# Late loads on ScalarE's queue, and products of zeros in TensorE's waits, in an eight-core transformer block

## Chip, cores and metric

One Trainium2 chip, all 8 cores. The metric is the device time of the slowest core in microseconds (us). Two cores work on each of the 4 sequences, each on half of its query tiles.

## What is computed

Three layers over x of shape (4, 1024, 128), each with its own layer norm in front:

```python
x = x + 0.5 * ffn(layernorm(x))        # layer 0
x = x + attn(layernorm(x))             # layer 1
x = x + 0.5 * ffn(layernorm(x))        # layer 2

def attn(x):   # 16 heads of 8, keys and values of 4 heads repeated, ALiBi slopes added, all keys seen
    a = softmax(q @ k.T * 8 ** -0.5 + slope * rel)
    return (a @ v) @ Wo

def ffn(x):    # itself a block: causal attention, then 4 experts of which each token takes 2
    h = rms(x, n1_w); q, k = rms(h @ wq.T, qn_w), rms(h @ wk.T, kn_w); v = h @ wv.T
    x = x + zero_first_32((causal_softmax(q @ k.T * 8 ** -0.5) @ v) @ wo.T)
    y = rms(x, n2_w)
    w = top2_normalised(softmax(y @ gate_w.T))
    return x + zero_first_32(sum(w[e] * expert[e](y) for e in range(4)))   # gelu and silu experts
```

## The kernel before

Each core holds a sequence's 8 tiles of 128 tokens. Each layer has three kinds of work. **Preparation** (`p_...` steps), in chunks of two tiles: statistics and norm (VectorE and GpSimd), a transpose (`p_turn`), the products for queries, keys (`p_qk`) and values (`p_v`), in the ffn layers the norm of each head (`p_square`, `p_sum`, `p_root` with ScalarE's square root, `p_spread`), then a cut of queries and keys into three bf16 parts (`p_split`, ScalarE and GpSimd in turn). Six DMAs (`p_store`, line 1511) write the parts of a chunk to a scratch tensor in HBM and four (`stack`, line 1529) read them back in another arrangement, into QS and KS, where 48 rows of each half are the parts of a head. The 16 rows below hold masks, ALiBi terms and the row maxima; they are loaded at the start (`keys..`, `rows..`, set 0 for layers 0 and 2, set 1 for layer 1). **Attention**, in units of query and key tiles and groups of 4 heads: `max` steps (products at line 855, masks at line 858, maxima by VectorE at line 1146), `split` and `turn` to bring the maxima into the stack (a small DMA, line 1542), `score` steps (line 878, exponential on ScalarE at line 1029), `values` steps (eight products of line 899 for a unit with two query tiles), `evac` and `out`. **Output and experts** (`m_...` steps): the turn of the attention output, its product with wo (line 969), the experts' first products (line 1000), activations (line 1114) and last products (line 1010). The last chunk of layer 2 is one tile of 128 tokens, and its steps depend on each other in a chain.

The order of the steps on each engine is made at build time by a planner (`plan`, line 522), from `all_steps`, which gives each step its engine, its assumed duration and what it depends on. It runs a clock of its own; where an engine is free it takes, of the steps that are ready, the one with the longest path to the end plus `URGENCY` of its kind (and `PREP_URGENCY` or `DONE_URGENCY` of its layer), less `RELUCTANCE` where ScalarE would need another function table, less `SWITCH_RELUCTANCE` where TensorE would change between `values` steps and others. `LANDING` holds the assumed time of a DMA from issue to landing. Semaphores keep the order right, whatever the real times are: each engine runs its list strictly in order and stands at a wait until it is met. Results of TensorE go through a ring of six PSUM banks (2 to 7); banks 0 and 1 hold the sums of `values`.

All DMAs are issued by SyncE (SP): 16 loads first, in the order of `LOADS` (line 288), without waits, then stores, stacks and turns in the planned order. `w_late` is the 2050 KB of weights that are first needed by the output products; `keys10` to `rows11`, 256 KB each, are first needed in layer 1. `draw` on GpSimd makes the identity and mask tiles; TensorE's first transpose needs them.

Of the kernel before, what the change touches and what calls it, by code (L numbers as in the profile page):

```python
# [8 lines left out]
BF16 = mybir.dt.bfloat16  # L9
# [7 lines left out]
P = 128  # L17
# [4 lines left out]
BANK = 512  # L22
# [16 lines left out]
LAYERS = 3  # L39
# [18 lines left out]
HROWS = 64  # L58
# [225 lines left out]
def gelus(l, c):  # L284
# [6 lines left out]
URGENCY = {'diag': -203.4,  # L291
           'draw': -165.6,
           'evac': -107.4,
           'load': 41.4,
           'm_ao': 49.8,
           'm_aturn': 125.9,
           'm_down': 21.6,
           'm_gate': 10.4,
           'm_gelu': -1.3,
           'm_logits': -38.5,  # L300
           'm_norm': 68.2,
           'm_out': 62.9,
           'm_rexp': 95.8,
           'm_rms': 30.3,
           'm_route': -97.8,
           'm_silu': 4.8,
           'm_square': 182.9,
           'm_u': 33.1,
           'm_x': 77.0,
           'm_yturn': 53.2,  # L310
           'max': -1.2,
           'ones': -104.6,
           'out': 23.5,
           'p_norm': 137.3,
           'p_qk': 10.0,
           'p_root': -171.5,
           'p_split': -212.8,
           'p_spread': 65.3,
           'p_square': -130.0,
           'p_stats': 64.4,  # L320
           'p_store': 114.8,
           'p_sum': 38.7,
           'p_turn': 39.9,
           'p_v': 14.5,
           'rescale': -149.5,
           'score': 33.4,
           'split': 71.7,
           'stack': -152.8,
           'turn': -1.6,
           'values': -10.7,  # L330
           'w_early': 36.8,
           'w_late': -91.7}
# [9 lines left out]
LANDING = {("load", "x0"): 2.0, ("load", "w_early"): 3.5, ("load", "vectors"): 3.0, ("load", "heads"): 3.0,  # L342
           ("load", "x1"): 3.0, ("load", "x2"): 3.5, ("load", "x3"): 4.0, ("load", "keys00"): 5.0, ("load", "rows00"): 6.0,
           ("load", "keys01"): 7.0, ("load", "rows01"): 8.0, ("load", "w_late"): 18.0, ("load", "keys10"): 20.0,
           ("load", "rows10"): 21.0, ("load", "keys11"): 22.0, ("load", "rows11"): 23.0, ("p_store",): 2.4, ("stack",): 2.5}
ISSUE_US = 0.65
# [14 lines left out]
def all_steps():  # L361
# [12 lines left out]
    step(("w_late",), ("v", 0.97, [("d", ("load", n)) for n in ("vectors", "w_late")]))  # L374
    late = ("v", ("w_late",))
# [3 lines left out]
    for i, (l, u, g) in enumerate(SEQ):  # L379
# [4 lines left out]
        for s in maxes:  # L384
            _, _, _, _, j, a, lo, hi = s
            n = hi - lo
            ps = {("d", ("stack", l, c)) for c in chunks_over(l, (position(l, a), 1)) + chunks_over(l, (lo // P, n // P))}
            ps = sorted(ps) + [("d", ("load", f"{k}{l % 2}{e}")) for e in range(2) for k in ("keys", "rows")]
# [133 lines left out]
def plan():  # L522
# [20 lines left out]
    def length(op):  # L543
        if op[0] == "d":
            return ops[op][0] + LANDING.get(op[1][:2], LANDING.get(op[1][:1], DMA_US))
        return ops[op][0] + SIGNAL
# [130 lines left out]
def macaron_kernel(nc, x, weights, vectors, head_of, key_rows, query_rows, out):  # L677
    ctx = ExitStack()
    with ctx:
# [13 lines left out]
        negrows = sb("negrows", [P, 2, P], BF16)  # L693
        headsum = sb("headsum", [P, H], FP32)


# [58 lines left out]
        for e in "tsvg":  # L755
            for s in order[e]:
                name = SIGNALS.get((e, s[0]), OTHERS.get(e))
# [5 lines left out]
        for name in LOADS:  # L763
            sm["d_" + name] = sem("d_" + name)
# [43 lines left out]
        def exps(l, u, g, kt):  # L808

            at, n = exps_at[l, u, g, kt], next(p[2] for p in pieces(l, u) if p[0] == kt)  # L810
            return EXPS[:, :, at:at + n * P]

        def readers_of_yt(l, c):
            return [("m_gate", l, c)] + [up(l, c, name) for name in OF_TOKENS]
# [4 lines left out]
        with nc.Block() as block:  # L819
            @block.tensor  # L820
            def _(pe):
# [193 lines left out]
            def _(act):  # L1015
# [356 lines left out]
            def _(pool):  # L1372
# [114 lines left out]
            def _(sp):  # L1487
                for s in order["d"]:
                    if s[0] == "load":
                        extra = [slice(HROWS * e + EXTRA, HROWS * (e + 1)) for e in range(2)]  # L1490
                        halves = {f"x{c}": slice(lo, lo + n) for c, (lo, n) in enumerate(PREP[0])}
                        to, source = {
                            "vectors": lambda n: (VEC[:, :], vectors), "heads": lambda n: (headsum[:, :], head_of),
                            "w_early": lambda n: (W[:, 0:WAT["gate"]], weights[:, 0:WAT["gate"]]),
                            "w_late": lambda n: (W[:, WAT["gate"]:], weights[:, WAT["gate"]:]),
                            **{f"keys{b}{e}": lambda n: (KS[extra[int(n[-1])], int(n[-2]), :], key_rows)
                               for b in range(2) for e in range(2)},
                            **{f"rows{b}{e}": lambda n: (QS[extra[int(n[-1])], int(n[-2]), :], query_rows[int(n[-2]), int(n[-1])])
                               for b in range(2) for e in range(2)},
                            **{k: lambda n: (x_tiles[:, halves[n]], x_source[:, halves[n]]) for k in halves}}[s[1]](s[1])  # L1500
                        sp.dma_start(to, source).then_inc(sm["d_" + s[1]], 16)
# [103 lines left out]
```

## Time and profile before

| | |
|---|---|
| median of 3 runs | 616.17 us (614.53 to 618.31) |
| profiled execution, its own time | 618.75 us |
| span on the slowest core (core 4) | 617.0 us |
| spans of the other cores | 607.4 (core 3) to 615.3 us |
| TensorE busy | 562.1 us (91%) |
| VectorE busy | 433.0 us (70%) |
| ScalarE busy | 410.1 us (66%) |
| GpSimd busy | 146.9 us (24%) |

The span goes from the first to the last instruction of one core; the execution's own time is longer by what lies around it. In the page's rows of 40 slices each slice is 15.4 us. PE is TensorE, DVE VectorE, ACT ScalarE, POOL GpSimd, SP SyncE; SPq is SP's queue of DMA issues, and q1 is the one row of DMA queues that the kernel's own transfers use.

### The profile page before, as it was taken

The numbers are of one execution on the slowest core, as the hardware profiler recorded it, in microseconds if no ns is written. First come the engines' busy times: TensorE is split into PE (matmuls) and PEld (weight loads), VectorE is DVE, ScalarE is ACT, GpSimd is POOL, SyncE is SP. The second block draws the span as 40 slices with busy tenths as digits, with TensorE's granted clock in tenths as the row PEclk, the third lists the DMA queues.
The fourth block names the chain that finished last, engine by engine and source line by source line (L and its number), as shares of the span: only waits on it lengthen the run. The fifth ranks groups of instructions, "written<-read, shape, count | busy, mean of one in ns | idle before, by whom it ended". The sixth has DMA issues, their size and how long they took to land.

```text
span 617.0 us, 12718 instructions; the slowest of 8 cores (607.4 to 617.0 us)
## 1 busy us (share of the span) xinstructions
PE 562.1 (91%) x4854; PEld 282.9 (46%) x4854; DVE 433.0 (70%) x1080; ACT 410.1 (66%) x766; POOL 146.9 (24%) x407
## 2 busy tenths in 40 slices
PE   3629999999999999999978999999999999999976
PEld 2417445657544544354312232244334545656755
DVE  4317697685999486886569899987796657296433
ACT  2213657857675877688864677679878978838633
POOL 7223342141413022110301011032203224411110
PEclk9555599989999997999988899999999999999998
DMA  8953220012120002100210000001220110300000
GB/s 128 215 131 105 77 78 2 1 36 70 38 71 3 1 2 57 49 2 1 67 38 2 2 2 2 2 3 33 81 62 4 41 40 3 80 2 2 12 5 5
DMA packets 26077, 23.99 MB, mean 39 GB/s; under 512 B 5728, under 2 KB 23424, under 8 KB 25728
## 3 DMA queue, kind: packets, MB, share of 16 engines
q1 hardware_dynamic: 26016, 23.18, 14.9%
q8 instruction: 38, 0.62, 0.4%
q14 instruction: 23, 0.19, 0.1%
HBM read 13.84 MB, written 8.91 MB: 37 GB/s over the span
## 4 chain that ended last, share of the span: by engine, by line
PE 66%; DVE 18%; DMA 6%; ACT 4%; POOL 2%; issue 2%; SPq 2%; POOLq 0%; DVEq 0%; ACTq 0%
PE PS L878 16%; PE PS L899 16%; DVE NM L1146 13%; PE PS L855 9%; PE PS L1000 9%; PE PS L835 4%; PE PS L858 3%; PE PS L1010 3%; DMA QS<-scratch_parts 3%; DMA scratch_parts<-PARTS 2%; ACT EXPS L1029 2%; PE PS L922 2%; PE PS L868 1%; PE PS L942 1%; DVE WS L1360 1%
## 5 line engine op out<-in xcount | busy, mean ns | idle before, releaser
L1146 DVE TENSOR_REDUCE NM<-PS 128x1 f32<-128x512 f32 (+1 forms) x544 | 314.3, 632 | 78.5 <-PE PS L855 42.8
L1029 ACT ACTIVATE EXPS<-PS 128x512 f32<-128x512 f32 x496 | 279.2, 599 | 95.9 <-PE PS L878 91.7
L878 PE MATMUL PS<-QS,KS 64*128 64x256 bf16 (+2 forms) x992 | 193.1, 280 | 7.7 <-DVE NM L1146 3.7
L855 PE MATMUL PS<-KS,QS 64*128 64x512 bf16 (+1 forms) x544 | 160.6, 382 | 18.4 <-DMA QS<-scratch_parts 15.6
L899 PE MATMUL PS<-EXPS,V 128*32 128x256 f32 (+2 forms) x1984 | 159.5, 398 | 1.8 <-ACT EXPS L1029 1.7
L878 PEld LDWEIGHTS PS<-QS,KS 64*128 64x128 bf16 x992 | 62.5, 94 | 147.8 <-issue 56.1
L855 PEld LDWEIGHTS PS<-KS,QS 64*128 64x128 bf16 x544 | 44.1, 97 | 45.2 <-issue 20.7
L899 PEld LDWEIGHTS PS<-EXPS,V 128*32 128x32 f32 x1984 | 40.9, 109 | 48.9 <-issue 35.4
L1000 PE MATMUL PS<-HID,W 128*128 128x256 f32 (+1 forms) x266 | 61.5, 374 | 0.8 <-ACT HID L1114 0.8
L1429 POOL CAST CT<-NM 128x8 bf16<-128x8 f32 (+2 forms) x44 | 8.5, 192 | 198.5 <-DVE NM L1157 98.9
L1415 POOL TENSOR_SCALAR_AFFINE_SELECT EXPS<-EXPS 128x512 f32<-128x512 f32 x48 | 30.7, 641 | 102.9 <-ACT EXPS L1029 96.5
L858 PE MATMUL PS<-negrows,rowsel 64*128 64x128 bf16 x384 | 50.3, 237 | 0.0
L1000 PEld LDWEIGHTS PS<-HID,W 128*128 128x128 f32 x266 | 44.8, 199 | 11.2 <-issue 4.7
L858 PEld LDWEIGHTS PS<-negrows,rowsel 64*128 64x128 bf16 x384 | 36.5, 105 | 12.1 <-issue 1.7
L1037 ACT ACTIVATE OT<-PS 128x256 f32<-128x256 f32 (+2 forms) x44 | 17.8, 407 | 27.3 <-PE PS L899 27.1
L1467 POOL TENSOR_TENSOR SQ<-QK,PARTS 128x256 f32<-128x256 f32 (+1 forms) x24 | 15.0, 630 | 52.3 <-ACT PARTS L1083 52.2
L1114 ACT ACTIVATE HID<-PS 128x512 f32<-128x512 f32 (+2 forms) x42 | 19.3, 505 | 11.8 <-PE PS L1000 11.5
L1029 ACT ACT_TABLE_LOAD x19 | 24.4, 1283 | 0.3
L1010 PE MATMUL PS<-W,HID 128*128 128x96 f32 x192 | 23.3, 278 | 0.5 <-ACT HID L1114 0.5
L1010 PEld LDWEIGHTS PS<-W,HID 128*128 128x128 f32 x192 | 22.0, 192 | 2.2 <-issue 1.3
L1173 DVE COPY CTS<-PS 24x256 bf16<-24x256 bf16 (+3 forms) x44 | 12.6, 286 | 14.2 <-PE PS L868 13.5
L835 PE MATMUL PS<-ident,OT 128*128 128x128 f32 x96 | 19.8, 299 | 1.2 <-ACT OT L1037 0.7
(116 smaller groups left out, 456.0 us busy)
## 6 DMA issues: line engine op xcount, KB each, us to landing
KS<-scratch_parts SPq DMA_DIRECT2D x24, 192.0 KB
scratch_parts<-PARTS SPq DMA_DIRECT2D x20, 192.0 KB, 2.1
QS<-scratch_parts SPq DMA_DIRECT2D x16, 192.0 KB
scratch_parts<-PARTS SPq DMA_DIRECT2D x20, 128.0 KB, 2.0
W<-weights SPq DMA_DIRECT2D x1, 2050.0 KB, 17.4
scratch_parts<-PARTS SPq DMA_DIRECT2D x24, 64.0 KB, 1.7
KS<-key_rows SPq DMA_DIRECT2D x4, 256.0 KB, 14.9
QS<-query_rows SPq DMA_DIRECT2D x4, 256.0 KB, 16.1
```

The costliest lines, as they stand in the source:

```text
L835: last = pe.transpose(to[:, t * P:(t + 1) * P], source(t), ident[:, :])
L855: last = pe.matmul(to[:, 0:hi - lo], head_of_stack(QS, g, l, j, a, 1), head_of_stack(KS, g, l, j, lo // P, (hi - lo) // P), start=True, st ...
L858: last = pe.matmul(to[:, at - lo:at - lo + P], rowsel[rows_of(g), k, :], negrows[rows_of(g), k, :], start=False, stop=(k == 1))
L878: last = pe.matmul(to[:, k * n * P:(k + 1) * n * P], head_of_stack(KS, g, l, j + k, kt, 1), head_of_stack(QS, g, l, j + k, lo, n), start=T ...
L899: last = pe.matmul(to[32 * j:32 * j + 32, (lo - a0) * P:na * P], V[:, l % 2, kt, VW * h:VW * h + 32], exps(l, u, g, kt)[:, j, :], start=(k ...
L1000: last = pe.matmul(to[:, k * n:(k + 1) * n], wcol(name, at, at + P), rows, start=(i == 0), stop=(i == len(src) - 1))
L1010: last = pe.matmul(to[:, e * OUTW:(e + 1) * OUTW], hidden[:, k, t * P:(t + 1) * P], wcol(f"d{e}", k * D + KEEP0, (k + 1) * D), start=(k == ...
L1029: act.activation(exps(l, u, g, kt)[:, j:j + many, :], ring_bank(s, many * n).rearrange("p (j n) -> p j n", j=many), ACT.Exp).then_inc(sm[" ...
L1037: act.activation(OT[:, i % 2, 0:UNITS[l][u][1] * P], sums_bank(l, u, g), ACT.Copy).then_inc(sm["s_evac"], 1)
L1114: act.activation(m.RAW[name][:, :, 0:n], raw, ACT.Gelu).then_inc(sm["s_gelu"], 1)
L1146: dve.tensor_reduce(NM[:, i % 2, (lo - k0 * P) // BANK, a - a0, j:j + 1], ring_bank(s, hi - lo), AXX, ALU.max, negate=True).then_inc(sm["v ...
L1415: pool.affine_select(out=square, in_=square, compare_op=ALU.is_ge, fill=0.0, base=0, pattern=[[0, 4], [1, P]], channel_multiplier=-1).then ...
```

## The change

The five late loads (`w_late`, `keys10`, `rows10`, `keys11`, `rows11`) leave SP. ScalarE issues them, as steps of its own order, behind a wait for the landing of `rows01`, the last of the early loads. TensorE multiplies a tile of zeros (`idle`, 256 bf16 columns, made by GpSimd in `draw`) by the bf16 identity into bank 0, whose contents nobody reads at these places, a fixed number of times after certain steps of the first chunk of layer 0 and the last chunk of layer 2. Nearly all weights of the planner have new values, and so the order on all engines is another.

```diff
-    "keys00", "rows00", "keys01", "rows01", "w_late", "keys10", "rows10", "keys11", "rows11"]
+    "keys00", "rows00", "keys01", "rows01"]
+LATE_LOADS = ["w_late", "keys10", "rows10", "keys11", "rows11"]
...
-           'load': 41.4,
+           'load': -175.4,
...
-           'p_stats': 64.4,
+           'p_stats': 36.7,
...
-           'w_late': -91.7}
+           'w_late': 27.7}
...
+LAST = len(DONE[LAYERS - 1]) - 1
+KEEP_BUSY = {("draw",): 14, ("p_turn", 0, 0): 2, ("p_v", 0, 0): 3, ("p_sum", 0, 0): 8, ("m_aturn", LAYERS - 1, LAST): 3,
+             ("m_ao", LAYERS - 1, LAST): 14, ("m_yturn", LAYERS - 1, LAST): 2, ("m_gelu", LAYERS - 1, LAST, "e3a"): 2,
+             ("m_gelu", LAYERS - 1, LAST, "e2b"): 4, ("m_gelu", LAYERS - 1, LAST, "e2c"): 4}
...
-RELUCTANCE = 36.0
-PREP_URGENCY = [130.6, 95.8, 9.0]
-DONE_URGENCY = [48.1, -51.3, -2.4]
-SWITCH_RELUCTANCE = 8.3
+RELUCTANCE = 71.6
+PREP_URGENCY = [144.1, 102.8, 27.2]
+DONE_URGENCY = [76.6, 45.8, 71.9]
+SWITCH_RELUCTANCE = 22.1
...
+    for name in LATE_LOADS:
+        step(("load", name), ("s", 0.1, [("d", ("load", LOADS[-1]))]))
...
+        idle = sb("idle", [P, 2 * P], BF16)
...
+                def keep_busy(s):
+
+                    for _ in range(KEEP_BUSY.get(s, 0)):
+                        pe.matmul(PS[:, 0:BANK // 4 * 2], identb[:, :], idle[:, :], start=True, stop=True)
+
+                pe_waits.wait_ge("g_draw", sm, 1)
+                keep_busy(("draw",))
+                before_this = None
                 for s in order["t"]:
+                    keep_busy(before_this)
+                    before_this = s
...
                 for s in order["s"]:
-                    if s[0] == "score":
+                    if s[0] == "load":
+                        act_waits.wait_ge("d_rows01", sm, 16)
+                        to, source = load_of(s[1])
+                        act.dma_start(to, source).then_inc(sm["d_" + s[1]], 16)
+                    elif s[0] == "score":
...
+                        pool.memset(idle[:, :], 0.0)
```

`load_of` holds the same sources and targets as the code that SP ran before.

## Rows read from the trace of the kernel before

**Rows 1.** The page, slowest core: span, busy us, clock in 40 slices.

```profile
span 617.0 us, 12718 instructions; the slowest of 8 cores (607.4 to 617.0 us)
PE 562.1 (91%) x4854; PEld 282.9 (46%) x4854; DVE 433.0 (70%) x1080; ACT 410.1 (66%) x766; POOL 146.9 (24%) x407
PEclk9555599989999997999988899999999999999998
```

**Rows 2.** Waits of TensorE, whole span: total us, times, longest.

```profile
PE PS L855 <- DMA QS<-scratch_parts: 15.6, 3, 13.4
PE PS L835 <- DVE HN L1228: 8.8, 2, 8.5
```

**Rows 3.** Chain of waits, 0 to 80 us: start us, us, what.

```profile
22.64 11.82 DMA scratch_parts<-PARTS
34.48 0.83 SPq L1529
36.76 6.14 DMA QS<-scratch_parts
```

**Rows 4.** DMA issues, 18 to 25 us: count, KB, median us to landing.

```profile
scratch_parts<-PARTS SPq DMA_DIRECT2D x2, 192.0 KB, 12.3
```

**Rows 5.** DMA issues in 100 to 300 us.

```profile
scratch_parts<-PARTS SPq DMA_DIRECT2D x7, 192.0 KB, 2.1
```

**Rows 6.** DMA issues of the whole span, the page.

```profile
W<-weights SPq DMA_DIRECT2D x1, 2050.0 KB, 17.4
```

**Rows 7.** Windows of 2 us: engines' busy us, PEclk, DMA share, GB/s last.

```profile
18.00:20.00 2.00, 2.00 (x7) 1.53 (x7) 0.87 (x2) 0.98 (x3) 0.88 (x2) 0.50 1.08 459
26.00:28.00 2.00, 1.51 (x6) 1.46 (x7) 0.81 (x2) 0.34 (x1) 0.00 (x0) 0.50 1.15 131
```

**Rows 8.** Timeline in order of time: start us, us, engine, line.

```profile
4.31 0.30 POOL L1404 TENSOR_SCALAR_AFFINE_SELECT negrows<-negrows 64x128 bf16<-64x128 bf16 x1
5.67 0.42 SPq L1501 DMA_DIRECT2D QS<-query_rows  x1
14.25 0.39 ACT L1019 ACTIVATE V<-PS 128x256 f32<-128x256 f32 x1 [0.80 <-PE PS L930]
14.65 1.28 ACT L1067 ACT_TABLE_LOAD   x1
16.62 0.63 ACT L1067 ACTIVATE SQ<-ROOT 128x512 f32<-128x512 f32 x1 [0.68 <-DVE ROOT L1238]
```

**Rows 9.** DMA issues in 4 to 6.1 us.

```profile
QS<-query_rows SPq DMA_DIRECT2D x2, 256.0 KB, 10.0
```

**Rows 10.** TensorE's timeline, last chunk: core 3, then core 4.

```profile
596.13 4.61 PE L1000 MATMUL PS<-HID,W 128*128 128x128 f32 x20 [0.79 <-ACT HID L1114]
607.58 2.76 PE L1000 MATMUL PS<-HID,W 128*128 128x128 f32 x20 [0.79 <-ACT HID L1114]
```

**Rows 11.** Core 3, mask products in 47 to 51 and 51 to 55 us.

```profile
L858 PE MATMUL PS<-negrows,rowsel 64*128 64x128 bf16 x16 | 2.1, 311 | 0.0
L858 PE MATMUL PS<-negrows,rowsel 64*128 64x128 bf16 x18 | 2.2, 216 | 0.0
```

**Rows 12.** Core 4, mask products in 67 to 71 and 71 to 75 us.

```profile
L858 PE MATMUL PS<-negrows,rowsel 64*128 64x128 bf16 x10 | 1.7, 311 | 0.0
L858 PE MATMUL PS<-negrows,rowsel 64*128 64x128 bf16 x10 | 1.4, 273 | 0.0
```

**Rows 13.** SP's timeline, fourth stack: core 4, then core 3.

```profile
80.26 0.72 SPq L1529 DMA_DIRECT2D KS<-scratch_parts  x1
72.43 0.72 SPq L1529 DMA_DIRECT2D KS<-scratch_parts  x1
```

**Rows 14.** Chain of waits, 560 to 617 us.

```profile
568.63 0.36 PE PS L899 x8
569.31 0.57 PE PS L899 x16
```

**Rows 15.** Windows, core 4, 300 to 400 us.

```profile
300.00:400.00 100.00, 90.64 (x557) 24.85 (x557) 84.31 (x168) 65.28 (x123) 8.23 (x33) 0.93 0.05 16
```

More of the change, by code:

```diff
@@ L288 @@
 LOADS = ["x0", "w_early", "vectors", "heads"] + [f"x{c}" for c in range(1, len(PREP[0]))] + [
-    "keys00", "rows00", "keys01", "rows01", "w_late", "keys10", "rows10", "keys11", "rows11"]
-URGENCY = {'diag': -203.4,
-           'draw': -165.6,
-           'evac': -107.4,
-           'load': 41.4,
[L295 to L319, printed above, removed]
-           'p_stats': 64.4,
[L321 to L331, printed above, removed]
-           'w_late': -91.7}
@@ new lines @@
+    "keys00", "rows00", "keys01", "rows01"]
+LATE_LOADS = ["w_late", "keys10", "rows10", "keys11", "rows11"]
+URGENCY = {'diag': -269.1,
+           'draw': -36.7,
+           'evac': -288.6,
+           'load': -175.4,
+           'm_ao': 101.3,
+           'm_aturn': 178.1,
+           'm_down': 38.7,
+           'm_gate': -0.9,
+           'm_gelu': 22.5,
+           'm_logits': 59.1,
+           'm_norm': 120.6,
+           'm_out': -11.4,
+           'm_rexp': 356.5,
+           'm_rms': 151.6,
+           'm_route': -188.8,
+           'm_silu': 2.5,
+           'm_square': -80.5,
+           'm_u': 59.3,
+           'm_x': 47.9,
+           'm_yturn': 194.3,
+           'max': -8.3,
+           'ones': 175.3,
+           'out': 28.8,
+           'p_norm': 119.9,
+           'p_qk': 424.1,
+           'p_root': -320.5,
+           'p_split': -225.3,
+           'p_spread': 5.8,
+           'p_square': -41.1,
+           'p_stats': 36.7,
+           'p_store': 201.5,
+           'p_sum': -24.1,
+           'p_turn': -9.8,
+           'p_v': -3.3,
+           'rescale': -198.6,
+           'score': 24.0,
+           'split': 54.0,
+           'stack': -244.6,
+           'turn': 8.8,
+           'values': 6.1,
+           'w_early': -160.3,
+           'w_late': 27.7}
@@ L343 @@
            ("load", "x1"): 3.0, ("load", "x2"): 3.5, ("load", "x3"): 4.0, ("load", "keys00"): 5.0, ("load", "rows00"): 6.0,
-           ("load", "keys01"): 7.0, ("load", "rows01"): 8.0, ("load", "w_late"): 18.0, ("load", "keys10"): 20.0,
-           ("load", "rows10"): 21.0, ("load", "keys11"): 22.0, ("load", "rows11"): 23.0, ("p_store",): 2.4, ("stack",): 2.5}
+           ("load", "keys01"): 7.0, ("load", "rows01"): 8.0, ("load", "w_late"): 16.0, ("load", "keys10"): 20.0,
+           ("load", "rows10"): 20.0, ("load", "keys11"): 20.0, ("load", "rows11"): 20.0, ("p_store",): 2.4, ("stack",): 2.5}
 ISSUE_US = 0.65
@@ L373, in all_steps @@
     step(("w_early",), ("v", 0.4, [("d", ("load", n)) for n in ("vectors", "w_early")]))
-    step(("w_late",), ("v", 0.97, [("d", ("load", n)) for n in ("vectors", "w_late")]))
+    step(("w_late",), ("v", 0.97, [("s" if n in LATE_LOADS else "d", ("load", n)) for n in ("vectors", "w_late")]))
     late = ("v", ("w_late",))
@@ L387, in all_steps @@
             ps = {("d", ("stack", l, c)) for c in chunks_over(l, (position(l, a), 1)) + chunks_over(l, (lo // P, n // P))}
-            ps = sorted(ps) + [("d", ("load", f"{k}{l % 2}{e}")) for e in range(2) for k in ("keys", "rows")]
+            ps = sorted(ps) + [("s" if l % 2 else "d", ("load", f"{k}{l % 2}{e}")) for e in range(2) for k in ("keys", "rows")]
             if part == 1:
@@ L543, in length @@
     def length(op):
-        if op[0] == "d":
+        if op[0] == "d" or op[1][0] == "load":
             return ops[op][0] + LANDING.get(op[1][:2], LANDING.get(op[1][:1], DMA_US))
@@ L762, in macaron_kernel @@
             sm[n] = sem(n)
-        for name in LOADS:
+        for name in LOADS + LATE_LOADS:
             sm["d_" + name] = sem("d_" + name)
@@ L811, in exps, with load_of @@
             return EXPS[:, :, at:at + n * P]
+        def load_of(name):
+            extra = [slice(HROWS * e + EXTRA, HROWS * (e + 1)) for e in range(2)]
+            halves = {f"x{c}": slice(lo, lo + n) for c, (lo, n) in enumerate(PREP[0])}
+            to, source = {
+                "vectors": lambda n: (VEC[:, :], vectors), "heads": lambda n: (headsum[:, :], head_of),
+                "w_early": lambda n: (W[:, 0:WAT["gate"]], weights[:, 0:WAT["gate"]]),
+                "w_late": lambda n: (W[:, WAT["gate"]:], weights[:, WAT["gate"]:]),
+                **{f"keys{b}{e}": lambda n: (KS[extra[int(n[-1])], int(n[-2]), :], key_rows)
+                   for b in range(2) for e in range(2)},
+                **{f"rows{b}{e}": lambda n: (QS[extra[int(n[-1])], int(n[-2]), :], query_rows[int(n[-2]), int(n[-1])])
+                   for b in range(2) for e in range(2)},
+                **{k: lambda n: (x_tiles[:, halves[n]], x_source[:, halves[n]]) for k in halves}}[name](name)
+            return to, source
         def readers_of_yt(l, c):
@@ L1021, in _ @@
                 for s in order["s"]:
-                    if s[0] == "score":
+                    if s[0] == "load":
+                        act_waits.wait_ge("d_rows01", sm, 16)
+                        to, source = load_of(s[1])
+                        act.dma_start(to, source).then_inc(sm["d_" + s[1]], 16)
+                    elif s[0] == "score":
                         _, l, u, g, kt, j, many = s
@@ L1489, in _ @@
                     if s[0] == "load":
[L1490 to L1500, printed above, removed]
+                        to, source = load_of(s[1])
                         sp.dma_start(to, source).then_inc(sm["d_" + s[1]], 16)
```

1 line of the change is left out of this document (added).

## The prediction

> **What bounds the kernel now.** I read the page first: TensorE is busy 562.1 of 617.0 us and its clock row stands at 5 in the second to fifth slice, 15 to 77 us [rows 1]. So the kernel is bound by TensorE, except where TensorE waits. The waits of TensorE come next: two of them are long, 8.5 us ahead of the very first transpose and 13.4 us ahead of the first product of the row maxima, which waits for the first stack [rows 2]. Both are before 43.2 us. Everything after it runs close to a busy TensorE, so what the start gives back should be kept to the end.
>
> The chain of waits says what the 13.4 us are [rows 3]: the last store of chunk 0 is issued about 22.6 us and lands after 11.82 us; then four stack reads are issued, and the last lands 6.14 us after its issue. The first number is not the price of a store. The same stores, 192 KB each, take 12.3 us in the stretch 18 to 25 us [rows 4] and 2.1 us in the stretch 100 to 300 us [rows 5]. What is ahead of them on SP's queue is w_late (2050 KB, 17.4 us to landing [rows 6]) and the four row loads of layer 1. The windows show the two kinds: 459 GB/s at 18 to 20 us, when the wide rows of w_late move, and 131 GB/s at 26 to 28 us, when the narrow key and query rows move, with the engines at full share in both [rows 7]. The waiting stores are behind about 1 MB of row loads: at 131 GB/s these are 7.8 us by themselves, most of the delay.
>
> **Part 1, late loads on ACT's queue: what it takes away.** The stores now stand behind no load on their own queue. Bounds: alone they land 2.1 us after issue [rows 5], a gain of 11.82 - 2.1 = 9.7 us; if the engines serve the late loads first all the same, 0. The late loads are not gone, and they start later (below), so stores and row loads meet. Sharing the engines evenly, 768 KB of stores take the time of about 1.5 MB at 131 to 459 GB/s [rows 7] 11.5 to 3.3 us from the first store, of which some 3.5 us are spent while the six are being issued; I take 7, so 3.5 us after the last issue, a gain of 8.3 us. The stack reads have the rest of the row loads beside them where they had stores before, so their 6.14 us stay.
>
> Here the Trainium skill bears on the choice. Its page "DMA: Bandwidth & Descriptors", section "Queues, rings and completion order", says that each DMA engine goes round between the queues that have work, a packet at a time; by that alone the stores pass the loads, near the upper end. The same page, "Issuing engines are not separate DMA queues", says that issuing from several engines saves only the issuing time; by that the gain of this part would be near 0 (rival C). No run so far has two queues of this kind at work, so the trace decides for neither.
>
> **What it adds.** ACT's new steps are ready in the planner's time at 13.5 us (eleven loads of 0.5 us, then a landing of 8.0). Until its square root ACT has nothing else to do there, so the five issues should stand right after the second V copy (14.25 us) and ahead of the square root (16.62 us) [rows 8]. The first of them waits for rows01: issued at 5.67 us [rows 8], landing 10.0 us later by the median of its pair [rows 9], so 15.7 us or later; I take 16. Five issues cost 5 x 0.42 us [rows 8] to 5 x 0.83 us [rows 3], 2.1 to 4.2 us; I take 2.5, as most of SP's load issues were at 0.42. Behind them stands the table load of 1.28 us, which was hidden at 14.65 us before [rows 8] and now comes late. The square root moves from 16.6 to 16 + 2.5 + 1.3 = 19.8 us: +3.2 us on the chain to the first stack; bounds 0 (loads planned elsewhere) and +5 (the dear issues). Waiting behind that instruction are the square root, the splits, and through them TensorE's spreads, POOL's splits and the stores; all shift by the same amount. SP loses five issues it did at 6.1 to 8.4 us, when nothing of it was due: 0.
>
> Start together: -8.3 + 3.2 = **-5 us**, from -9.5 to +5. The first stack should be in at about 38 us.
>
> **Part 2, products of zeros at the start.** 14 of them after draw, which ends at 4.6 us, later by a memset (0.25 us) [rows 8]. The nearest row for one is 20 products of 128 f32 columns in 4.61 us at the lower clock, 0.23 us each [rows 10]: 14 x 0.23 = 3.2 us, done at 8.1 us, ahead of the first transpose at 8.5 us [rows 2]. If each took 0.41 us, it would be 5.7 us and 2 us in the way; I take 0. The 2, 3 and 8 after p_turn, p_v and p_sum stand in waits for ACT, POOL or DVE and cost at most 0.7 us, which the waits hide.
>
> What are they worth? The row maxima of core 4 run at the lower clock (1.2 GHz): on core 3 the 128-column mask products take 311 ns before 51 us and 216 after [rows 11], on core 4 311 until 71 us and a mean of 273 in the next four [rows 12], so its clock comes back near 74. Both cores begin these products at the same time. At the fourth stack core 3 is ahead by 80.26 - 72.43 = 7.8 us [rows 13]. That is the price of 23 us at the lower clock, a third of the time. With the clock high from the first maximum on, another 8 us x 1/3 = 2.7 would come, 10.5 in all. But the added products all lie before 23 us, and the wait before the first maximum stays without any: about 5 to 8 us instead of 13.4. I see no reason in the trace that the clock would be high at its end; a shorter pause may help. Taken: **-2 us**, from -10.5 to +1.
>
> **Part 3, new weights of the planner.** The order of the steps changes everywhere. One term has a sign that can be read off: SWITCH_RELUCTANCE goes from 8.3 to 22.1, so TensorE changes less often between the value products and the rest. It does so 468 times in the order of before. A change has a price: eight value products alone take 0.36 us of the chain, sixteen together 0.57 us [rows 14], so a group joined to another saves 0.15 us. A fifth of some 234 runs joined would give 47 x 0.15 = 7 us, a tenth 3.5. Against it, the order may bunch the maxima where VectorE is nearly the bound: from 300 to 400 us TensorE idles 9.4 us with VectorE at 84 of 100 us [rows 15]. Taken: **-3 us**, from -8 to +9 (that idling doubled). RELUCTANCE acts on ACT's table loads, and ACT has slack over the span: 0.
>
> **Part 4, the tail.** 29 products of zeros stand in the last chunk's waits. Where the clock fell in the last chunk, 20 products take 4.61 us on core 3; where it was back, 2.76 us on core 4 [rows 10]. The products ahead of these are slow on both, but two table loads of ACT hide most of them. So 1 us on core 4, 2.5 us on a core such as 3; against that up to 0.5 us where a zero product is still running when its wait ends. Taken: **-1.5 us**, from -2.5 to +0.5.
>
> **Sum.** The profiled execution took 618.75 us, 1.75 more than its span; the median of the runs is 616.17. -5 - 2 - 3 - 1.5 = -11.5: 618.75 - 11.5 = 607.2 for the profiled execution, and by the same difference 616.17 - 11.5 = **604.7 us** for the median.
>
> **Rivals.**
> A, the forecast: 604.7 us.
> B, the clock stays or comes back early on all eight cores. For it: core 3 did it with the same instructions. Against it: core 4 needed until 74 us [rows 12], and an unfilled pause remains. Time: the clock term -10.5 instead of -2, the tail -2.5 instead of -1.5: 604.7 - 9.5 = 595.2 us. The Trainium skill, "TensorE: Matmul & The Clock Gate", section "Part 1: The HAM clock gate", says that the throttled state is the default and activity releases it, which speaks for B. The trace agrees only in part: core 4 kept the lower clock for 31 us in which its TensorE counts as busy.
> C, the bytes are the bound, not the queue: stores still wait for the row loads, and the hold-up of ACT eats what is left. For it: the engines are at full share from 18 to 28 us [rows 7]. Start 0, clock 0, order 0, tail -1.5: 614.7 us.
> D, slower: the new order bunches maxima in layer 1 in front of VectorE. The place is the stretch 300 to 400 us; TensorE's 9.4 us of idling there [rows 15] would have to grow to three times that, +18.8, to outweigh start and tail: 616.17 - 5 - 1.5 + 18.8 = 628.5 us. It decides from +12.7 us on (slower by over 1%). Against it: VectorE's own sum of work is the same, and it is busy less than TensorE over the span.
>
> **How the numbers follow.** A 0.50, B 0.19, C 0.23, D 0.08. 1% is 6.2 us and about what a measurement of this kernel tells from no change; faster means under 610.0, slower over 622.3. A counts as faster in 0.43 and within in 0.07; B is faster; C is faster in 0.08, within in 0.14, slower in 0.01; D slower. Faster 0.70, within 0.21, slower 0.09. For 8 in 10 the range goes from a little under B (its terms are not all at their ends) to a little over C: 592 to 617 us. A by itself is 599 to 611.
>
> **What would show it.** In the profile after: a second queue in the list of queues, with the W load on it; the stores of chunk 0 landing 3 to 6 us after issue, not 12; a wait of ACT for a DMA near 15 us with the five issues behind it and the square root near 20 us; first row maximum near 38 us; the mask products at 311 ns there for some time on most cores (216 at once would be B); fewer and longer groups of value products; the last L1000 group at 2.8 us on all cores. I am wrong if stores still take 12 us, if the first maximum is at 43 us or later, or if TensorE's idle time in 300 to 400 us passes 20 us.

## The result, and the profile after

The kernel after takes 625.69 us (median of 15 runs), the kernel before 617.85 us beside it (15 runs). The ratio is 1.0104, 95% interval 1.0072 to 1.0136: slower by 1%, some 6.4 us. The prediction was 604.7 us, and its range ended at 617. In some executions one die (cores 0 to 3 or 4 to 7) ends over 1% later than the other at a lower granted clock, and these are left out of every ratio and median over cores below; the profiled execution of after (621.23 us) is one of them, by its second die, so its spans are not compared with those of before, and its first 50 us are read on core 0, which belongs to the other die.

The page of after, slowest core:

```profile
span 619.5 us, 12870 instructions; the slowest of 8 cores (605.1 to 619.5 us)
PE 571.5 (92%) x4910; PEld 289.7 (47%) x4910; DVE 433.8 (70%) x1080; ACT 418.6 (68%) x772; POOL 145.7 (24%) x408
PEclk9567556999999999999599799999999999999999
...
q1 hardware_dynamic: 25744, 20.03, 12.5%
q10 hardware_dynamic: 272, 3.15, 2.3%
...
W<-weights ACTq DMA_DIRECT2D x1, 2050.0 KB, 10.7
```

There is a second queue, q10, with the late loads on it, in 272 packets of 11.6 KB on average (3.15 MB / 272); on q1 a packet has 0.8 KB (20.03 / 25744). The change does what it says. ACT is busy 8.5 us more than in [rows 1]: in the trace it loads a function table 50 times, before 44 times.

The wait that the change was to shorten, in TensorE's waits of core 0 (total us, times, longest):

```profile
PE PS L890 <- DMA QS<-scratch_parts: 14.9, 2, 13.9
```

It was 13.4 us at the longest on core 4 of before [rows 2]. The cores differ: the longest wait is 11.3 to 13.4 us over the eight cores of before and 11.6 to 14.8 in after, the median core has 12.6 and 13.7. So the wait is no shorter, and it begins later. The chain of waits of core 0 (start us, us, what):

```profile
5.66 11.07 DMA QS<-query_rows
16.76 0.38 ACTq L1060
...
18.95 0.69 ACTq L1060
19.67 1.28 ACT L1106
20.96 0.64 ACT SQ L1106
...
28.86 10.10 DMA scratch_parts<-PARTS
38.98 0.82 SPq L1559
...
41.25 6.42 DMA QS<-scratch_parts
```

In ACT's timeline the second V copy stands ahead of it, with what it waited for in brackets:

```profile
14.78 0.38 ACT L1054 ACTIVATE V<-PS 128x256 f32<-128x256 f32 x1 [0.80 <-PE PS L965]
```

Read with [rows 3] and [rows 8] this is the whole start. ACT has its V copy done at 15.16 and issues the first late load at 16.76, when rows01 has landed. Five issues (0.38, 0.44, 0.44, 0.80, 0.69) and the table load stand in front of the square root, which comes at 20.96 instead of 16.62. The last store then lands 10.1 us after its issue, where it was 11.8, so the stack is issued at 38.98 instead of 34.48, and the first row maximum of core 0 starts at 47.91, where that of core 4 of before started at 43.14. For the median of the eight cores the square root comes at 20.8 us instead of 17.2 and the first maximum at 47.5 instead of 43.1.

What did the DMA engines do while the stores waited? Queues of core 0 in the stretches 26 to 30, 30 to 33 and 33 to 36 us (packets, MB, share of the engines); the first store was issued at 23.41:

```profile
q10 hardware_dynamic: 63, 0.52, 103.3%
...
q10 hardware_dynamic: 45, 0.33, 90.1%
q1 hardware_dynamic: 43, 0.02, 8.1%
...
q1 hardware_dynamic: 1103, 0.54, 72.6%
q10 hardware_dynamic: 16, 0.05, 11.1%
```

From 26 to 30 us not one packet of the stores' queue is in the records, though SP is done with issuing the six stores at 29.41; then it gets as many packets as q10 and 8% of the engines' time; only when q10 has run dry does it get 1103 packets in 3 us. In 22 to 30 us all 139 packets are q10's.

TensorE's timeline in after, the start on core 0 and the end on core 6:

```profile
4.91 3.17 PE L866 MATMUL PS<-idle,identb 128*128 128x256 bf16 x14 [4.91 <-POOL negrows L1444]
8.34 0.69 PE L860 MATMUL PS<-ident,HN 128*128 128x128 f32 x2 [0.27 <-DVE HN L1267]
```

```profile
610.72 1.16 PE L1035 MATMUL PS<-HID,W 128*128 128x128 f32 x8 [1.69 <-ACT HID L1153]
```

The 14 zeros take 3.17 us and are out of the way before the first transpose. At the end a product takes 145 ns (1.16 us / 8), and so it does on all eight cores of after, where it was 231 on core 3 and 138 on core 4 [rows 10]; cores 5 and 7 of before were slow there as well.

The third thing is the clock. The mask products show it by their duration, as in [rows 11, 12]: 311 ns at the lower level, 216 at the higher. Here is core 4 of after in 76 to 81 and 91 to 96 us:

```profile
L893 PE MATMUL PS<-negrows,rowsel 64*128 64x128 bf16 x10 | 1.8, 311 | 0.0
...
L893 PE MATMUL PS<-negrows,rowsel 64*128 64x128 bf16 x15 | 2.0, 222 | 0.0
```

Such rows, read in stretches of 5 us on each core, give the time from which the higher level stays, read as far as 111 us; single later stretches at the lower level are left out (core 6 of after had the higher level in 51 to 61 us and lost it again). The kernels of the experiments stand in the same table:

```
start of the 5-us stretch from which the mask products stay under 300 ns (all: always)
core                              0    1    2    3    4    5    6    7
before                           71   66   66   51   71   66   71   71
after                            76   71   86   76   91   81  106   91
e1  new order alone              66   96   71   86  106   71   71   71
e2  zeros alone                  71   66   66   71   66   66   71   66
e4  old order, rows late         56   61   41   66   56   61   61   41
e8  e4 + zeros, 40 in the wait   61   56   56   56  all   61  all   56
e9  e1 + burst in the maxima     81   86   86   86   61   66   71   66
e11 new order, rows late         76   86   86   76   76   86   91   86
e10 e11 + burst in the maxima    56   71   61   66   71   61   76   66
```

### The profile page after: what moved, and what is told of

Read it like the earlier page. It is cut to its first block, busy times and chain, and to the rows that moved or that the text cites. A ratio compares the mean times of both kernels' runs of the same rounds, so it can differ in the third digit from the quotient of the medians.

```text
span 619.5 us, 12870 instructions; the slowest of 8 cores (605.1 to 619.5 us)
## 1 busy us (share of the span) xinstructions
PE 571.5 (92%) x4910; PEld 289.7 (47%) x4910; DVE 433.8 (70%) x1080; ACT 418.6 (68%) x772; POOL 145.7 (24%) x408
## 3 DMA queue, kind: packets, MB, share of 16 engines
q1 hardware_dynamic: 25744, 20.03, 12.5%
q10 hardware_dynamic: 272, 3.15, 2.3%
## 4 chain that ended last, share of the span: by engine, by line
PE 73%; DVE 12%; DMA 6%; ACT 3%; SPq 2%; issue 1%; POOL 1%; ACTq 0%; POOLq 0%; DVEq 0%
PE PS L934 19%; PE PS L913 18%; PE PS L890 11%; DVE NM L1185 9%; PE PS L1035 8%; PE PS L860 5%; PE PS L893 3%; PE PS L1045 3%; DMA QS<-scratch_parts 3%; DMA QS<-query_rows 2%; DMA scratch_parts<-PARTS 2%; PE PS L957 2%; PE PS L903 1%; ACT EXPS L1068 1%; PE PS L1004 1%
## 5 line engine op out<-in xcount | busy, mean ns | idle before, releaser
L913 PE MATMUL PS<-QS,KS 64*128 64x256 bf16 (+2 forms) x992 | 195.2, 283 | 5.7 <-DVE NM L1185 2.9
L890 PE MATMUL PS<-KS,QS 64*128 64x512 bf16 (+1 forms) x544 | 165.7, 385 | 15.3 <-DMA QS<-scratch_parts 13.5
L934 PE MATMUL PS<-EXPS,V 128*32 128x256 f32 (+2 forms) x1984 | 163.3, 407 | 1.3 <-ACT EXPS L1068 1.3
L913 PEld LDWEIGHTS PS<-QS,KS 64*128 64x128 bf16 x992 | 64.3, 95 | 142.9 <-issue 49.8
L890 PEld LDWEIGHTS PS<-KS,QS 64*128 64x128 bf16 x544 | 45.7, 97 | 39.8 <-issue 18.2
L1035 PE MATMUL PS<-HID,W 128*128 128x256 f32 (+1 forms) x266 | 57.8, 360 | 2.3 <-ACT HID L1153 2.1
L893 PE MATMUL PS<-negrows,rowsel 64*128 64x128 bf16 x384 | 53.0, 239 | 0.0
L1035 PEld LDWEIGHTS PS<-HID,W 128*128 128x128 f32 x266 | 43.6, 190 | 12.3 <-issue 4.2
L893 PEld LDWEIGHTS PS<-negrows,rowsel 64*128 64x128 bf16 x384 | 38.3, 105 | 15.2 <-issue 6.7
L1212 DVE COPY CTS<-PS 24x256 bf16<-24x256 bf16 (+3 forms) x44 | 12.6, 287 | 22.1 <-PE PS L903 21.7
L860 PE MATMUL PS<-ident,OT 128*128 128x128 f32 x96 | 21.5, 316 | 1.3 <-ACT OT L1076 0.7
```

What stands on the lines that cost most here:

```text
L890: last = pe.matmul(to[:, 0:hi - lo], head_of_stack(QS, g, l, j, a, 1), head_of_stack(KS, g, l, j, lo // P, (hi - lo) // P), start=True, st ...
L893: last = pe.matmul(to[:, at - lo:at - lo + P], rowsel[rows_of(g), k, :], negrows[rows_of(g), k, :], start=False, stop=(k == 1))
L913: last = pe.matmul(to[:, k * n * P:(k + 1) * n * P], head_of_stack(KS, g, l, j + k, kt, 1), head_of_stack(QS, g, l, j + k, lo, n), start=T ...
L934: last = pe.matmul(to[32 * j:32 * j + 32, (lo - a0) * P:na * P], V[:, l % 2, kt, VW * h:VW * h + 32], exps(l, u, g, kt)[:, j, :], start=(k ...
L1035: last = pe.matmul(to[:, k * n:(k + 1) * n], wcol(name, at, at + P), rows, start=(i == 0), stop=(i == len(src) - 1))
```

## The experiments

Each compares with the kernel before on the same chip. All edits are to the kernel after, with the parts not named undone; the memset of the zeros stays in each. A ratio has its 95% interval in brackets.

### One part at a time

**e1_weights**: only the new weights and the order that they give.

```diff
-    "keys00", "rows00", "keys01", "rows01"]
-LATE_LOADS = ["w_late", "keys10", "rows10", "keys11", "rows11"]
+    "keys00", "rows00", "keys01", "rows01", "w_late", "keys10", "rows10", "keys11", "rows11"]
+LATE_LOADS = []
...
+KEEP_BUSY = {}
```

> The changed kernel with the loads back on SP's queue and no products of zeros: only the planner's weights are new (and the tile of zeros is still filled). Theory 1 (the loss comes from the start: the loads on ACT hold its square root back by some 4 us, and the stores still take 12 us): then this kernel is as the kernel before, ratio 0.995 to 1.005, first row maximum at 43 us. Rival 2 (the new order loses by itself, since in layer 0 it leaves TensorE at the lower clock for longer): ratio 1.004 to 1.012, the mask products at 311 ns past 80 us on several cores. Rival 3 (the products of zeros cost): as theory 1 here.

Measured: 1.0081 [1.0045, 1.0116], 624.36 us. Rival 2 held: the order alone costs 5.0 us (0.0081 x 617.85). TensorE's order is that of after, step for step. Its start is that of before: in the chain of waits the stores and stack reads stand as in [rows 3].

```profile
23.09 11.10 DMA scratch_parts<-PARTS
...
36.47 6.05 DMA QS<-scratch_parts
```

What differs is the spread of the cores. In its profile:

```profile
core 0: 597.2 us, clock 0.993
...
core 4: 622.5 us, clock 0.912
```

(The clock of core 0 is read too high: its mask products still take 311 ns until 66 us.) The median of all cores' spans over its executions is 610.0 us, under the 612.3 of before; the median of the slowest core's is 621.6, over 615.8. The spans scatter with a standard deviation of 7.6 us instead of 3.6. The slowest core makes the time, and in the table the slow ones (1 and 4) are those that stay at the lower level until 96 and 106 us. On core 4 TensorE counts as busy all that time (windows: us, PE busy, clock, DMA share, GB/s):

```profile
76.00:91.00 15.00, 15.00 (x92) 0.50 0.33 91
91.00:106.00 15.00, 15.00 (x88) 0.50 0.00 1
```

What comes after the return counts too. Cores 2 and 7 both return near 70 us and end at 606.2 and 597.9 us; here they are in 110 to 350 us:

```profile
110.00:350.00 240.00, 231.59 (x1782) 0.96 0.10 28
110.00:350.00 240.00, 231.28 (x1827) 1.00 0.10 28
```

Core 2 falls back to the lower level there for about 0.04 x 2 x 240 = 19 us, core 7 hardly at all. At a third of the time, the price of [rows 13], that is some 6 of the 8.3 us between them.

How long are the cores at one and the same clock? Those with a mean granted clock of 0.935 to 0.945 span 606.5 us in e1 (mean of 13) and 613.1 in e2 below, which has the old order (55). The pair with the late loads on ACT says the same: 610.1 in after (17) and 616.8 in e3 (28). This sorts executions and is no experiment; by it the new order's work is 6 to 7 us shorter, and what it loses it loses by the clock of its slowest cores.

**e2_zeros**: the old weights and loads, the change's zeros alone (`KEEP_BUSY` as in after).

> The kernel before with nothing but the products of zeros. Theory 1 and rival 2: within 0.3% of the kernel before; the first row maximum stays at 43 us and the lower clock stands there, since all products at the start lie before 17 us; the last chunk runs at the upper clock and is 1 to 2.5 us shorter, ratio 0.996 to 1.000. Rival 3 (they cost): ratio above 1.004, the square root of chunk 0 later than 16.6 us.

Measured: 0.9985 [0.9957, 1.0014]. The table shows the return of the clock at 66 to 71 us, as before. From VectorE's last centring of UM (L1308, in before L1269) to the end of the span it is 18.9 us on five cores and 20.5 on three; before it was 19.6 on four and 20.1 to 21.5 on the others. So the zeros are worth some 0.7 us at the end; at the start no gain is seen, and the ratio by itself does not tell either from 0.

**e3_act**: the old weights, the late loads on ACT alone.

```diff
-           'load': -175.4,
+           'load': 41.4,
...
-SWITCH_RELUCTANCE = 22.1
+SWITCH_RELUCTANCE = 8.3
...
+KEEP_BUSY = {}
```

> The kernel before with nothing but the late loads issued by ACT. Theory 1: square root of chunk 0 at 20.9 us instead of 16.6, the stores of chunk 0 take 12 us to land as before, first row maximum at 47 to 48 us, ratio 1.005 to 1.009. Rival 2: the start is later by the same 4 us, but the loss of the changed kernel is mostly elsewhere, so this one shows 1.000 to 1.004.

Measured: 1.0073 [1.0042, 1.0104], 623.91 us. Theory 1 held. TensorE's order is that of before. The chain of waits and ACT's timeline of its slowest core show both halves, the loads' landing and the square root at 20.82 us, and stores that still wait:

```profile
5.65 11.36 DMA QS<-query_rows
...
28.53 10.66 DMA scratch_parts<-PARTS
...
41.49 7.16 DMA QS<-scratch_parts
```

```profile
19.52 1.28 ACT L1104 ACT_TABLE_LOAD   x1 [4.99 <-issue]
20.82 0.63 ACT L1104 ACTIVATE SQ<-ROOT 128x512 f32<-128x512 f32 x1
```

The first stores, 192 KB each, took 12.8 us, as in [rows 4] (12.3). The square root is 4.2 us later than in [rows 8]; for the median of the eight cores it is 3.7 us later (20.9 against 17.2), the first row maximum 3.9 us (47.0 against 43.1), and the kernel is 4.5 us longer (0.0073 x 617.85). The hold-up goes to the end, and the second queue gives nothing against it.

The three parts add up to 0.81 + 0.73 - 0.15 = +1.39%, and the change itself measured +1.04% [0.72, 1.36]. With their own intervals the two agree.

### The bytes or the queue

**e4_rows_late**: old order, all loads on SP, no zeros; the four row loads of layer 1 are issued after the fourth stack.

```diff
-        step(("load", name), ("d", 0.5, []))
+        step(("load", name), ("d", 0.5, [("d", ("stack", 0, 3))] if name[4:5] == "1" and name[:4] in ("keys", "rows") else []))
```

> The kernel before with the four row loads of layer 1 issued by SP after the stack of chunk 3 instead of at the start; w_late stays where it was. Theory 1 (the row loads, few packets of 16 KB each at 131 GB/s, are what the stores stand behind): stores of chunk 0 land 3 to 5 us after issue instead of 12, first row maximum at 34 to 36 us, and that is kept to the end: ratio 0.984 to 0.992. Rival 4 (w_late is what they stand behind): stores still take 8 us or more, first maximum at 39 us or later, ratio 0.993 to 1.000.

Measured: 0.9877 [0.9833, 0.9920], 612.21 us. Theory 1 held, and the order on every compute engine is that of before. With the row loads gone from in front of them, on the same queue and with w_late still ahead, the stores take 4.0 us:

```profile
scratch_parts<-PARTS SPq DMA_DIRECT2D x4, 192.0 KB, 4.0
```

```profile
21.99 2.93 DMA scratch_parts<-PARTS
...
27.21 6.48 DMA QS<-scratch_parts
```

On the slowest core the longest wait of TensorE for the first stack is 5.2 us instead of 13.4 and the first maximum starts at 33.9 us instead of 43.1; for the median core it is 4.8 instead of 12.6, and 34.5 instead of 43.1. Of these 8.6 us 7.6 are left at the end (0.0123 x 617.85).

**e12_act_rows_late**: as e3_act, with the row loads behind the fourth stack; only w_late is issued by ACT ahead of its square root.

```diff
-        step(("load", name), ("s", 0.1, [("d", ("load", LOADS[-1]))]))
+        step(("load", name), ("s", 0.1, [("d", ("load", LOADS[-1]))] + [("d", ("stack", 0, 3))] * (name != "w_late")))
```

> The old order without products of zeros; ACT issues w_late ahead of the square root, as in e3_act, but the four row loads of layer 1 only after the stack of chunk 3. Theory 10 (with two queues it is the row loads, not the bytes of w_late, that keep the stores waiting): square root at 18 to 19.5 us (one issue instead of five, the landing of rows01 still ahead of it), stores of chunk 0 land 3 to 6 us after issue beside 2 MB of w_late, first row maximum at 35 to 38 us, ratio 0.986 to 0.994, 0.3% or more above e4_rows_late for the hold-up. Rival 11 (any load in flight on the other queue keeps them waiting): stores take 8 us or more, first maximum at 41 us or later, ratio 0.996 to 1.003.

Measured: 0.9912 [0.9886, 0.9939], 613.98 us, between e3 and e4 as theory 10 had it. TensorE's order is that of before. Four issues fewer bring the square root to 18.90 us; the stores take 6.4 us, a little more than the 3 to 6 of theory 10, and the wait is 7.1 us. DMA issues of its slowest core:

```profile
W<-weights ACTq DMA_DIRECT2D x1, 2050.0 KB, 10.0
scratch_parts<-PARTS SPq DMA_DIRECT2D x2, 192.0 KB, 6.4
```

e3 against e12 is the pair for the stores: two queues in both, and 1 MB of row loads beside the stores or not, 12.8 or 6.4 us. But w_late keeps them waiting as well. The first store is issued at 21.36 us; the queues of the same core in 23 to 25 and in 26 to 27 us:

```profile
q10 hardware_dynamic: 34, 0.56, 85.8%
...
q1 hardware_dynamic: 505, 0.25, 83.8%
q10 hardware_dynamic: 16, 0.02, 4.7%
```

In all of 18 to 25 us there is no packet of q1 on this core. So rival 11 had the mechanism (whatever is in flight on the other queue is served first) though not the size, and theory 10 the size: what the row loads decide is how long that lasts.

### Can zeros hold the clock?

**e5_fill_old** and **e6_fill_new**: 80 zeros behind the last transpose of the first preparation, so that they fill the wait for the first stack, with the old order and with the new one (e1).

```diff
+KEEP_BUSY = {("p_turn", 0, 3): 80}
```

> The kernel before with 80 products of zeros after the transpose of chunk 3, in the wait for the first stack, and no others. Theory 5 (what the start costs above the wait itself is the lower clock after it, and products in the wait end it): the mask products take 216 ns from the first row maximum at 43 us on, on all cores, where they took 311 ns until 66 to 73 us; ratio 0.982 to 0.990, since TensorE does the first 25 us of work in about two thirds of the time. Rival 6 (zeros do not bring the clock back, or it falls again at once in this work): 311 ns as before; ratio 0.999 to 1.010, the excess over 1 where the 80 products outlast the wait.

> The planner's new weights with the loads on SP (as e1_weights) and the same 80 products of zeros in the wait for the first stack. Theory 5: what the new order loses against the old one is only that the lower clock lasts to 75 to 105 us on some cores; with the clock up from the first maximum on, its cores end together, near the fastest ones of e1_weights (597 us), ratio to the kernel before 0.968 to 0.982. Rival 7 (the new order has waits or dearer steps of its own): ratio 0.990 or more, and more than e5_fill_old by 0.005.

Measured: 1.0002 [0.9963, 1.0040] and 1.0054 [1.0004, 1.0104]. Core 3 of e5, TensorE's timeline and then windows of 2 us (us, PE busy, clock, DMA share, GB/s):

```profile
29.92 10.26 PE L864 MATMUL PS<-idle,identb 128*128 128x256 bf16 x80
```

```profile
32.00:34.00 2.00, 2.00 (x17) 0.83 0.46 113
34.00:36.00 2.00, 2.00 (x21) 1.00 0.03 9
...
40.00:42.00 2.00, 0.18 (x2) 1.00 0.93 249
42.00:44.00 2.00, 0.95 (x13) 0.73 0.63 183
44.00:46.00 2.00, 2.00 (x15) 0.50 0.10 29
```

Theory 5 failed for both. The zeros lift the clock within the wait, but they do not fill it:

```profile
43.05 0.41 PE L888 MATMUL PS<-KS,QS 64*128 64x256 bf16 x2 [2.87 <-DMA QS<-scratch_parts]
```

They end at 40.18 us, TensorE stands idle for 2.87 us, and the clock has begun to fall when the first maximum starts. On the other cores the gap is 2 to 4 us. On seven of eight cores the maxima then ran at 311 ns until 66 to 71 us as if nothing had been done; core 7 had them at 216 ns until 66 us and then lost the clock. With the new order the slowest core's median is 621.0 us against 621.6 in e1: the spread is not cured either.

**e7_late_fill24** and **e8_late_fill40**: e4 with the change's zeros and 24 or 40 more in the same place, where the wait is short and the zeros reach closer to its end.

```diff
+KEEP_BUSY = {("p_turn", 0, 3): 24, ("draw",): 14, ("p_turn", 0, 0): 2, ("p_v", 0, 0): 3, ("p_sum", 0, 0): 8, ("m_aturn", LAYERS - 1, LAST): 3,
```

> The old order with the four row loads of layer 1 issued late (as e4_rows_late), the products of zeros of the change, and 24 more in what is left of the wait for the first stack. If both gains stand by themselves: first maximum at 34 us with the mask products at 216 ns from there or within a few us, ratio 0.970 to 0.980. If 24 are too few to bring the clock back, as in e4_rows_late: 0.984 to 0.990, mask products at 311 ns until about 60 us.

> As e7_late_fill24 with 40 instead of 24. They outlast the wait by up to 3.5 us where the clock is low, and the first maximum comes at 35 to 37 us; with the clock up from then on the ratio is 0.970 to 0.982. It is below e7_late_fill24 if 24 do not bring the clock back, above it by 0.002 to 0.005 if they do.

Measured: 0.9929 [0.9900, 0.9958] and 0.9884 [0.9847, 0.9922]; e4 has 0.9877. Both miss the 0.970 to 0.982 that were expected. In e8, where the zeros end at most 1 us before the first maximum on most cores, the first maxima run at 216 ns on all cores, six lose it again between 36 and 56 us, and cores 4 and 6 still have it at 76 us (table). The median of all cores falls from 604.8 us (e4) to 601.1, that of the slowest only from 609.9 to 608.4: no gain that the ratio resolves.

**e9_burst_new**, **e10_late_burst**, **e11_late_new**: a burst of 24 zeros inside one step of the maxima that runs at 70 to 89 us in e9 and at 63 to 77 us in e10, into the bank that the step itself is about to fill. e9 is e1 with it; e11 is the new order with the rows late and the change's zeros, e10 the same with the burst.

```diff
+BURST = {('max', 0, 1, 1, 3, 3, 0, 512): 24}
...
+                        for _ in range(BURST.get(s, 0)):
+                            pe.matmul(to[:, 0:2 * P], identb[:, :], idle[:, :], start=True, stop=True)
```

> The planner's new weights, loads on SP (as e1_weights), no zeros but one group of 24 products of zeros inside one max step of unit 1 of layer 0, near 76 us, into the bank that the step's own product then overwrites. Theory 8 (the new order's loss is only that the lower clock lasts to 85 to 105 us on some cores; by itself the order is some 10 us faster): the mask products take 216 ns from about 82 us on all cores, the slowest core ends near 612 us instead of 622, ratio 0.988 to 0.998, 0.010 or more below e1_weights. Rival 9 (the slow cores of the new order are slow for another reason as well, the clock being a sign of it): ratio 1.004 or more, though the clock is back at 82 us, since the group costs 2.6 to 5.4 us.

> As e9_burst_new, with the four row loads of layer 1 after the stack of chunk 3 and the change's own products of zeros. If the 9 us of the stores and the clock add up: first maximum at 34 us, clock back by 75 us on all cores, ratio 0.970 to 0.983. By rival 9: 0.990 or more.

> As e10_late_burst without the group of 24. Theory 8: some cores keep the lower clock to 80 or 95 us and the slowest of them sets the time, ratio 0.985 to 0.998, at least 0.006 above e10_late_burst. Rival 9: the same as e10_late_burst or less, by what the group costs.

Measured: e9 gives no ratio, as its six runs scatter from 615.7 to 640.7 us. e10 has 0.9848 [0.9810, 0.9885], 609.46 us, the best of all kernels; e11 0.9865 [0.9807, 0.9924]. The difference of 0.006 that was expected between these two is not seen, nor excluded by the intervals; e10 misses the 0.970 to 0.983 of its first theory. The traces say more than the times. Core 3 of e9, the burst and the windows around it:

```profile
84.89 4.38 PE L888 MATMUL PS<-idle,identb 128*128 128x256 bf16 x24
```

```profile
80.00:85.00 5.00, 5.00 (x31) 0.50 0.27 78
85.00:90.00 5.00, 5.00 (x32) 0.68 0.31 92
90.00:95.00 5.00, 5.00 (x56) 1.00 0.20 70
```

Seven cores were at the lower level when their burst came (0 to 3 of e9; 1, 4 and 6 of e10). On each the mask products take 311 ns up to the burst, which begins at 68.7 to 84.9 us, and 216 ns right behind it, 4.0 to 4.6 us later. A return at such a time happens without a burst too (core 3 of e1, 86 us in the table), but hardly seven times within the burst. No core of e9 or e10 is late beyond 86 us, while e1 and after have cores at 106. On core 3 of e9 TensorE had been busy at the lower level with its own work for 40 us before.

## Why the prediction was wrong

**What bounds the kernel: right.** The end follows the start almost one to one (median core's first maximum against the time: e3 +3.9 us and +4.5, e4 -8.6 and -7.6), and the delay of the stores was that of 1 MB of row loads in front of them.

**Part 1, what it takes away: wrong, and the first of the two failed steps.** It read "the stores now stand behind no load on their own queue ... I take 7, so 3.5 us after the last issue, a gain of 8.3 us". The size of the delay was right: e4 cut TensorE's wait by 8.2 us on the slowest core, by 7.8 on the median one. But it is the bytes' delay and not the queue's. On a queue of their own the last store took 10.1 us, and until 30 us the engines worked through q10's loads with nothing of q1 between them. The assumption that the engines are shared evenly was the error; the lower bound of the step, a gain of 0, is what happened. The Trainium skill, "DMA: Bandwidth & Descriptors", section "Issuing engines are not separate DMA queues", says that issuing from several engines saves only the issuing time; the trace agrees, with 12.8 us for the 192 KB stores on the second queue against 12.3 on one. The Trainium skill, "DMA: Bandwidth & Descriptors", section "Queues, rings and completion order", has each engine alternate between queues packet by packet. In 30 to 33 us the counts are like that, 43 against 45, but in 26 to 30 us they are 0 against 63, and where they alternate the small packets get 8% of the time: it is no even sharing of bytes. The Trainium skill and the trace differ for the stretch without q1, and the measurement decides.

**Part 1, what it adds: right in kind, short in size.** Taken +3.2 us, square root at 19.8. Measured +4.3 in after (20.96) and +4.2 in e3 (20.82) against core 4 of before; for the median core +3.6 and +3.7. rows01 landed after 11.1 us, not 10.0, and the issues took 2.75 us together (0.38 + 0.44 + 0.44 + 0.80 + 0.69), not 2.5.

**Part 2: the zeros cost what was said and give nothing.** 3.17 us for 14, predicted 3.2; the row it was taken from has products of another shape and type, so that the match is so close is partly luck. e2's return times are those of before: -2 us was taken for the clock and the runs show no gain. Rival B was not reached by e5 to e8 either. e5 left the end of the pause unfilled; e8 filled it nearly to the end, had the clock up at the first maximum on all cores, and six of eight lost it again in the maxima.

**Part 3, the order: wrong, and the second failed step.** It took "-3 us" because SWITCH_RELUCTANCE rises and "TensorE changes less often between the value products and the rest". It doesn't: counted in both orders there are 468 such changes before and 468 after. A constant of the planner was read as its result, among forty other new constants. Measured: +5.0 us (e1). The place is not that of rival D either. Row of core 4 of e1, 300 to 400 us:

```profile
300.00:400.00 100.00, 92.59 (x519) 27.38 (x518) 76.85 (x158) 67.02 (x130) 8.80 (x34) 0.91 0.06 18
```

TensorE idles 7.4 us there (100 - 92.59) against 9.4 in [rows 15]. What the sum had at nothing is the order's effect on the clock: part 3 prices work alone, and part 2 gives the clock a term for the zeros and the pause alone. The order costs by its spread over the cores: the median core gains 2.3 us and the slowest loses 5.8, with the clock's return between 66 and 106 us instead of 51 to 71. At one and the same clock it is 6 to 7 us shorter (e1 against e2), so a gain in work is there, by luck, as the reason given for it is not.

**Part 4, the tail: right, half the size.** -1.5 was taken, e2 shows -0.7 us at the end of the typical core and -0.9 us in the time, with an interval that includes 0 (-2.7 to +0.9).

**The sum.** In place of -5 - 2 - 3 - 1.5 = -11.5 stand +4.5 (loads on ACT) + 5.0 (order) - 0.9 (zeros) = +8.6 us by the parts, and +6.4 measured together. Rival C had the queue right and gave 614.7; it put the start at 0, where +4.5 was measured, and the order at 0, where +5.0 was. Rival D had the sign by another mechanism.

**What stays open.** Why the clock stays down longer in the maxima of the new order on some cores, and why it falls again later on some (core 2 of e1) and not on others: no run changed that alone. Whether the burst makes the kernel faster is not settled (e9, e10 against e11), nor which order is better once the rows are late (0.9877 and 0.9865). Why no store packet is served for several microseconds beside q10 is seen, in after, e3 and e12, and not explained; no run swapped the two queues or cut the loads into smaller packets.

## What to carry to other kernels

A transfer that waits behind another was helped here by moving the other's bytes to a time when nothing is due (0.9877), not by a second queue (1.0073): look in the trace at what the engines carry while it waits. Before a compute engine is given DMA issues, price the wait of the first of them and everything behind it in that engine's order. Where the slowest of eight cores is the metric, compare the cores' spans and the time at which each gets its clock back; a change can make the median core faster and the kernel slower.

## What the hardware did that was not expected

- In 22 to 30 us of after the engines carried 139 packets of q10 and none of q1, with six stores of q1 issued from 23.41 us on; e12 shows the same beside w_late alone.
- The clock can stay at 0.50 with TensorE busy 30 of 30 us (e1, core 4), and a burst of 24 zeros in 4.38 us brings it to 1.00 (e9, core 3). The Trainium skill, "TensorE: Matmul & The Clock Gate", section "Part 1: The HAM clock gate", says that activity releases the throttle; the burst agrees, and core 4 of e1 shows a TensorE that is busy throughout and keeps the lower level.
- Over the cores of nine runs of after, a span is 5.0 us longer for each 0.01 of mean granted clock less (correlation -0.97).
